# Softmax weights normalised in the exponent: row sums from the score chunks, and a dispatch in half steps

## The chip, the cores and the metric

The kernel runs on one core of a Trainium2 chip. The time is device microseconds of one execution of the whole program. Engines are named as in the profile: PE (TensorE) with PEld for its weight loads, DVE (VectorE), ACT (ScalarE), POOL (GpSimd) and SP (SyncE, which here only issues transfers).

## The reference

Sixteen batches of 256 rows by 512 columns, `x`, and as many of a context, pass four residual layers; each begins with a layer norm of `x`.

1. Cross attention over a latent of 128: `theta` from the context, `phi` and `g` from the normalised `x`, a softmax of `theta . phi`, the product with `g`, a norm over the whole product, relu, an output projection, and the context added.
2. A dense layer with a bias and eight LoRA experts, two of them chosen per row with softmax gates.
3. Attention of 8 heads of width 32 over the 512 columns: queries from the normalised `x`, keys and values from the context, `softmax(q . k / sqrt(32))`, times `gamma`.
4. A mixture of 64 experts with 8 per row and 128 x 2 slots per expert: `silu(gate) * up`, then down, weighted and added to the row.

## The kernel before, in words

**Stages.** Per batch there are three blocks of work, and after all batches an expert stage.

- *Preparation* ("prep"): layers 1 and 2 of a batch, and the stacks for layer 3. `xn0/xn1` normalise the input, `theta`, `phi`, `g`, `s0..s3` (scores and their exponentials with a row sum), `n0..n3` (division by that sum), `t0..t3` (transposes), `lat0..lat3`, `mean`, `o0/o1`, then `xn2`, `x0/x1` (transposes), `b..`, `f..` (dense layer), `lora`, `gates`. `k_hi/k_lo` and `q_hi/q_lo` split the keys and queries into a part that the fast matmul form represents and the rest, and SP loads them with DMAs as stacks of 96 rows.
- *The core* (layer 3): per batch 32 score chunks (head, 128 queries against 512 keys, L693) and 32 key chunks (head, 128 keys against 512 queries, L702). A score chunk goes to bank 2 or 3, where VectorE takes each query's maximum (L1222) and releases the bank. The 16 maxima columns of a group of four heads (a "quad", 16 chunks) are transposed, split, and written by SP into two more rows of the query stack, so that the key chunk (98 rows) comes out with the maximum already subtracted; ScalarE takes its exponential into `p_t` (L968). The weighted product with the values (L714) runs for four heads side by side. The softmax's denominators are column sums of `p_t` by products with ones (L729, L736): GpSimd first adds two of the four chunks (L1499). Then ScalarE takes logarithm and exponential for the inverse (L980, L984), VectorE multiplies (L1238) and adds to `x` (L1244).
- *Dispatch*: norm, router logits, top 8 and slot numbers of a batch's two halves; then GpSimd sends its rows by 16 indirect DMAs (L1511).
- *Experts*: 64 times load weights and rows (SP), transposes, three split products per tile, and an add into the output. Its weights lie in the memory of the earlier stages, so it starts when the last batch has its slot numbers; its row loads start when all rows are sent.

**What orders the work.** Every engine runs its instructions in the order of one list. `schedule` writes it from hand-set tables: an event stands at a time in slots, one slot per key chunk, 32 per batch. A table gives each step's offset: preparation from `PREPARE` slots ahead of its batch, dispatch from the batch's end, `send` with a step between its DMAs. Score chunks stand `LEAD * 4` slots ahead of their key chunks. The times only sort; waits on semaphores do the rest. Score chunks and key chunks use two banks each, the weighted product one, and three are shared by all other stages.

```
                e.activation(p_t[step % 2][:, h, :], psum[n % 2][:, :], ACT.Exp, scale=SCALE).then_inc(free[n % 2], 1)
...
                e.tensor_reduce(max_col[quad % 2][:, h, c:c + 1], psum[2 + n % 2][:, :], X, ALU.max,
                                negate=True).then_inc(free[2 + n % 2], 1)
...
                    for h in range(H4):
                        m = e.matmul(bank[h * DQ:(h + 1) * DQ, :], ones[:, 0:DQ], p_sum[:, h, :], start=True, stop=False)
```

## Time and profile before

| | |
|---|---|
| median of 3 runs | 1699.25 us (1697.72 to 1699.53) |
| the profiled execution | 1695.48 us, span 1693.7 us |
| PE busy | 1509.2 us (89%) |
| DVE busy | 1279.1 us (76%) |
| ACT busy | 989.6 us (58%) |
| POOL busy | 802.5 us (47%) |

Busy times are of the whole span; the stages differ, and windows show them one by one. Matmuls are pipelined and their ends are modelled. A group's row sums all instructions of one line and shape; "idle before" is the time that the engine stood still ahead of them, with what released it.

### The profile page before, as it was taken

What the parts mean: (1) busy time and instruction counts of PE and PEld (TensorE: products, weight loads), DVE (VectorE), ACT (ScalarE), POOL (GpSimd) and SP (SyncE); (2) the same over time, 40 slices, a digit from 0 to 9 for tenths busy, and PEclk for the clock granted to TensorE, in tenths of its full rate; (3) what the DMA queues carried; (4) which work ended last, traced back from release to release, by engine and by line L of the source; (5) the groups of instructions that cost most, each with busy time, mean ns of one, the idle gap of its engine ahead of it and who ended that gap; (6) DMA issues with size and microseconds to landing.
All of it is one profiled execution on the core that took longest, in us unless ns stands there. A gap on an engine that the chain in (4) does not pass through costs nothing. (4 is left out here: it accounts for less than half of the span.)

```text
span 1693.7 us, 25739 instructions
## 1 busy us (share of the span) xinstructions
PE 1509.2 (89%) x8528; PEld 977.7 (58%) x8528; DVE 1279.1 (76%) x2866; ACT 989.6 (58%) x1874; POOL 802.5 (47%) x893
## 2 busy tenths in 40 slices
PE   4889999999999999999999989716999999999970
PEld 2444454544544544544544544316999999999960
DVE  3476678778778778788788777335999999999950
ACT  3446666656656656656656644404777777776740
POOL 5122335565565565565565555762444444444450
PEclk9889999999999999999999998957999999999995
DMA  9968874544544534533523422126999999999969
GB/s 325 305 219 301 269 245 137 173 140 158 171 136 148 170 118 131 155 91 118 142 73 99 109 61 60 36 87 228 300 313 315 300 312 311 303 310 310 305 95 196
DMA packets 156099, 329.25 MB, mean 194 GB/s; under 512 B 28010, under 2 KB 38122, under 8 KB 154944
## 3 DMA queue, kind: packets, MB, share of 16 engines
q1 hardware_dynamic: 115968, 247.80, 44.2%
q0 software_dynamic: 40000, 79.82, 21.5%
q8 instruction: 68, 1.11, 0.3%
q14 instruction: 63, 0.52, 0.1%
HBM read 149.64 MB, written 173.21 MB: 191 GB/s over the span
## 5 line engine op out<-in xcount | busy, mean ns | idle before, releaser
L1222 DVE TENSOR_REDUCE max_col<-bank 128x1 f32<-128x512 f32 x512 | 340.7, 682 | 154.7 <-PE bank L693 152.2
L968 ACT ACTIVATE p_t<-bank 128x512 f32<-128x512 f32 x512 | 294.2, 597 | 226.3 <-PE bank L702 216.9
L1511 POOL DMA_INDIRECT slot_rows<-row,slot_i x256 | 266.7, 1042 | 106.6 <-issue 69.5
L702 PE MATMUL bank<-q_stack,k_stack 98*128 98x512 f32 x512 | 275.4, 540 | 9.7 <-ACT p_t L968 5.1
L1499 POOL TENSOR_TENSOR p_sum<-p_t 128x512 f32<-128x512 f32 x128 | 169.3, 1331 | 133.7 <-ACT p_t L968 131.8
L811 PE MATMUL bank<-x_slots_t_hi,gate_up_hi 128*128 128x256 f32 x768 | 228.0, 297 | 1.5 <-DVE x_slots_t_lo L1353 1.4
L813 PE MATMUL bank<-x_slots_t_lo,gate_up_hi 128*128 128x256 f32 x768 | 217.9, 284 | 0.0
L812 PE MATMUL bank<-x_slots_t_hi,gate_up_lo 128*128 128x256 f32 x768 | 217.4, 283 | 0.0
L693 PE MATMUL bank<-k_stack,q_stack 96*128 96x512 f32 x512 | 210.6, 412 | 4.8 <-DVE max_col L1222 4.4
L702 PEld LDWEIGHTS bank<-q_stack,k_stack 98*128 98x128 f32 x512 | 96.8, 190 | 195.7 <-issue 167.9
L1553 POOL DMA_INDIRECT out_rows<-y_slots,row_ids x64 | 102.0, 1594 | 155.7 <-ACT y_slots L1050 142.2
L1553 POOL DMA_INDIRECT out_rows_odd<-y_slots,row_ids x64 | 100.5, 1570 | 128.5 <-ACT y_slots L1050 119.2
L811 PEld LDWEIGHTS bank<-x_slots_t_hi,gate_up_hi 128*128 128x128 f32 x768 | 147.2, 192 | 4.6 <-DVE x_slots_t_lo L1353 1.8
L812 PEld LDWEIGHTS bank<-x_slots_t_hi,gate_up_lo 128*128 128x128 f32 x768 | 147.3, 192 | 2.3
L813 PEld LDWEIGHTS bank<-x_slots_t_lo,gate_up_hi 128*128 128x128 f32 x768 | 146.9, 191 | 0.0
L714 PE MATMUL bank<-p_t,v_t 128*32 128x512 f32 x1024 | 137.2, 608 | 0.2 <-DVE head_sb L1238 0.2
L1378 DVE TENSOR_TENSOR gate_up_lo<-gate_up,gate_up_hi 128x768 fp32r<-128x768 f32 x128 | 124.8, 976 | 12.5 <-issue 5.6
L693 PEld LDWEIGHTS bank<-k_stack,q_stack 96*128 96x128 f32 x512 | 98.1, 192 | 52.2 <-issue 29.0
L671 PE MATMUL bank<-base_w,x_t 128*128 128x512 f32 x256 | 126.1, 605 | 0.0
L1050 ACT ACTIVATE y_slots<-bank,x_slots 128x512 f32<-128x512 f32 x128 | 87.9, 687 | 51.6 <-PE bank L832 51.6
L797 PE MATMUL bank<-ident,x_slots 128*128 128x128 f32 x512 | 77.8, 275 | 38.7 <-DMA x_slots<-slot_rows 38.7
L1059 ACT CAST gate_up_hi<-gate_up 128x768 fp32r<-128x768 f32 x128 | 106.1, 831 | 9.3 <-DMA gate_up<-in_gate_up 9.3
(187 smaller groups left out, 3072.7 us busy)
## 6 DMA issues: line engine op xcount, KB each, us to landing
gate_up<-in_gate_up SPq DMA_DIRECT2D x64, 768.0 KB
slot_rows<-row SPq DMA_DIRECT2D x64, 577.0 KB, 8.0
x_slots<-slot_rows SPq DMA_DIRECT2D x64, 577.0 KB
k_stack<-prob SPq DMA_DIRECT2D x192, 128.0 KB, 4.2
down<-in_down SPq DMA_DIRECT2D x64, 384.0 KB, 8.7
q_stack<-x_t SPq DMA_DIRECT2D x128, 128.0 KB
out_rows_odd<-row SPq DMA_DIRECT2D x17, 512.0 KB, 5.8
x<-in_x SPq DMA_DIRECT2D x16, 512.0 KB, 3.9
```

Source lines behind the costliest of these rows:

```text
L671: e.matmul(bank[:, :], x_t[:, k, c, :], base_w[:, c, :], start=c == 0, stop=False)
L693: e.matmul(psum[2 + n % 2][:, :], q_st[b % 2][0:SK, head, c * P:(c + 1) * P], k_st[b % 2][0:SK, head, :], start=True, stop=True).then_inc( ...
L702: e.matmul(psum[n % 2][:, :], k_st[b % 2][0:SKM, head, j * P:(j + 1) * P], q_st[b % 2][0:SKM, head, :], start=True, stop=True).then_inc(fu ...
L714: m = e.matmul(psum[4][h * DQ:(h + 1) * DQ, :], v_t[b % 2][:, j, head + h, :], p_t[step % 2][:, h, :], start=j == 0, stop=j == C - 1)
L811: e.matmul(dst, gu_hi[nw][:, c, cols], xt_hi[e_ % 2][:, c, :], start=c == 0, stop=False)
L812: e.matmul(dst, gu_lo[nw][:, c, cols], xt_hi[e_ % 2][:, c, :], start=False, stop=False)
L813: m = e.matmul(dst, gu_hi[nw][:, c, cols], xt_lo[e_ % 2][:, c, :], start=False, stop=c == C - 1)
L968: e.activation(p_t[step % 2][:, h, :], psum[n % 2][:, :], ACT.Exp, scale=SCALE).then_inc(free[n % 2], 1)
L1222: e.tensor_reduce(max_col[quad % 2][:, h, c:c + 1], psum[2 + n % 2][:, :], X, ALU.max, negate=True).then_inc(free[2 + n % 2], 1)
L1499: e.tensor_tensor(p_sum[:, h, :], p_t[(step - 1) % 2][:, h, :], p_t[step % 2][:, h, :], ALU.add).then_inc(p_sum_ok, 1)
L1511: e.indirect_dma_start(out=slots_dram, in_=rows[b % 2][:, k, :], in_offset=None, out_offset=bass.IndirectOffsetOnAxis(ap=slot_i[b % 2][:, ...
L1553: e.indirect_dma_start(out=out_odd if e_ % 2 else out, out_offset=bass.IndirectOffsetOnAxis(ap=row_ids[e_ % NI][:, q, :].bitcast(U32), axi ...
```

## The change

- ScalarE takes the exponential of each score chunk too, with the negated maximum as bias, and the sum along the row as a second result (`score_chunk` on ScalarE, 512 in all). The score bank is released by this instead of by the maximum.
- Per quad, ScalarE takes the logarithm of the 16 sum columns (`ln`), VectorE subtracts it from the negated maximum (`shift`), and this goes the way that the maxima went. The key chunk's exponential is then the normalised weight. The column sums, GpSimd's additions, logarithm and exponential of 512 columns, and the multiplication by the inverse go; VectorE adds `gamma` times the product to `x` in one operation.
- The factor of the scores moves into the query's norm (`rstd4`).
- VectorE takes `n0..n3`, `xn0/xn1` and `xn40/xn41` over from ScalarE; GpSimd takes `k_hi` from ScalarE and `k_lo` from VectorE. ScalarE writes `q_hi` directly with the norm. GpSimd's split of the LoRA weights moves from ahead of `lat_rstd` to behind the first `rstd2`.
- The last batch is dispatched in two halves (17 steps instead of 16), and the last three steps have tables of their own (`_NEXT`, `_LAST`). Row and slot buffers are three instead of two.
- PE gets dummy products of the identity: five in each batch, 44 in the first preparation, and up to 24 ahead of a dispatch step after the last weighted product.
- All tables are new; 18 instead of 24 fills go ahead of the first key stack; score chunks lead by 24 slots instead of 20.

```
-PREPARE = 64
...
-WEIGHTED = 6.75
-LEAD = 5
-FIRST_FILLS = 24
+PREPARE = 68
+TENSOR = {"theta": 6, "phi": 6.5, "g": 12, "s0": 7, "t0": 14, "lat0": 15.5, "s1": 8.5, "t1": 14.75, "lat1": 17.75, "s2": 11.5, "t2": 15, "lat2": 18.25, "s3": 11.75, "t3": 16.25, "lat3": 19.5, "mean": 23, "o0": 28.5, "o1": 29, "x0": 33.5, "b00": 34.75, "b01": 35.5, "b02": 37, "b03": 37.25, "f0": 37.25, "x1": 34.25, "b10": 36.25, "b11": 36.5, "b12": 36.75, "b13": 36.75, "f1": 37.25, "lora": 35.75, "gated": 37}
+SCALAR = {"xn20": 32.75, "xn21": 33, "theta": 6.75, "phi": 6.75, "g": 13.25, "s0": 9.25, "t0": 14, "s1": 10.5, "t1": 14.25, "s2": 12, "t2": 15.5, "s3": 12.5, "t3": 16.5, "lat": 19.75, "relu": 26.75, "x0": 33.25, "x1": 33.75, "gate_exp": 35.5, "gated": 36, "q_hi0": 39, "q_hi1": 39.5}
+VECTOR = {"stats0": 4, "stats1": 4.75, "s0": 9, "r0": 10.75, "s1": 9, "r1": 11.25, "s2": 11.5, "r2": 12, "s3": 11.75, "r3": 12.5, "n0": 10.75, "n1": 11.5, "n2": 12.25, "n3": 12.5, "moments": 21.75, "mean": 23, "scale0": 25.5, "scale1": 26.25, "o0": 28, "on0": 28.25, "o1": 29.25, "on1": 31, "b0": 37.5, "bn0": 38, "b1": 37.75, "bn1": 38.75, "lora": 34.5, "lora2": 35, "gates0": 35.5, "gates1": 36, "q_lo0": 39.75, "q_lo1": 40.5, "xn0": 5.75, "xn1": 6, "xn40": 39, "xn41": 39.25}
+GPSIMD = {"rstd": 2.5, "res0": 6.5, "res1": 7.75, "k_hi0": 15.5, "k_hi1": 19.25, "lat_rstd": 20, "rstd2": 22, "rstd4": 35.75, "k_lo0": 18, "k_lo1": 25.25}
...
+SCALAR_OUT = {"x0": 36.75, "x1": 35.25, "exp": 39.5}
...
+GPSIMD_OUT = {"rstd": 2, "send": 45.5}
...
+VECTOR_TAIL = {"add": 2.25}
+TENSOR_MAX = {"max": 2.75}
+SCALAR_MAX = {"ln": 1.25, "max": 2.75}
+VECTOR_MAX = {"shift": 1.25, "max_lo": 4.25}
+SYNC_MAX = {"max": 8.25}
+SUMS = 0.75
...
+TENSOR_LAST = {"x0": 12.25, "x1": 15.75, "route": 20.25, "place": 25.75}
...
+VECTOR_LAST = {"stats0": 3.25, "stats1": 7.75, "rows0": 11.5, "rows1": 12.75, "peak": 16.25, "top0": 18.25, "top1": 18.25, "top2": 20.75, "place0": 20.75, "place1": 21.5, "place2": 25}
+GPSIMD_LAST = {"rstd": 22.5, "send": 38.75}
...
+SEND_STEPS = 2, 1, 1
+def halves_of(s, nbatch):
+    return (0, 1) if s < nbatch - 1 else (s - nbatch + 1,)
+WEIGHTED = 5.5
+LEAD = 6
+KEEP_BUSY = {"c0": 0, "c1": 0, "c2": 0, "c3": 0, "c4": 0, "c5": 0, "c6": 0, "c7": 0, "c8": 0, "c9": 0, "c10": 0, "c11": 1, "c12": 0, "c13": 0, "c14": 0, "c15": 1, "c16": 0, "c17": 0, "c18": 0, "c19": 0, "c20": 2, "c21": 0, "c22": 0, "c23": 0, "c24": 0, "c25": 0, "c26": 0, "c27": 0, "c28": 1, "c29": 0, "c30": 0, "c31": 0}
+START_BUSY = {"theta": 0, "phi": 8, "g": 2, "s0": 1, "t0": 1, "lat0": 0, "s1": 0, "t1": 4, "lat1": 0, "s2": 0, "t2": 0, "lat2": 0, "s3": 8, "t3": 0, "lat3": 0, "mean": 8, "o0": 1, "o1": 4, "x0": 5, "b00": 0, "b01": 0, "b02": 1, "b03": 0, "f0": 0, "x1": 0, "b10": 0, "b11": 0, "b12": 1, "b13": 0, "f1": 0, "lora": 0, "gated": 0}
+END_BUSY = {"x0a": 18, "x1a": 1, "routea": 17, "placea": 24, "x0b": 19, "x1b": 24, "routeb": 24, "placeb": 7}
+FIRST_FILLS = 18
...
-        if "add" in core and n // H4 % C == 1:
-            out.append((n + 1, 2, ("add", n)))
+        if "total" in core:
+            out.append((n - AHEAD + SUMS, 1, ("score", n)))
...
+    for s in range(B + 1):
+        ks = halves_of(s, B)
+        origin = SLOTS * min(s + 1, B) - (SLOTS // HALF if ks == (0,) else 0)
+        n = max(0, min(2, s - B + 3))
+        table, step = dispatch[n], SEND_STEPS[n]
+        for what, o in table.items():
+            if what[-1] in "01" and what[:-1] in ("x", "stats", "rows") and int(what[-1]) not in ks:
+                continue
+            if what == "out" and ks == (0,):
+                continue
+            for n in range(len(ks) * dims["TOPK"] if what == "send" else 1):
+                out.append((origin + o + n * step, 5, ("disp", s, what, n)))
...
+    NROW = 3
+    NSCORE = 2
...
+                bank = 2 + n % NSCORE
+                take(bank, n // NSCORE)
+                for _ in range(KEEP_BUSY.get(f"c{n % BC}", 0)):
+                    e.matmul(psum[bank][:, 0:P], ident[:, :], ident[:, :], start=True, stop=True)
...
-                elif what == "sums0":
-                    w.wait_ge(p_sum_ok, H4 * (quad + 1))
-                    for h in range(H4):
-                        m = e.matmul(bank[h * DQ:(h + 1) * DQ, :], ones[:, 0:DQ], p_sum[:, h, :], start=True, stop=False)
-                    m.then_inc(p_sum_read, 1)
-                elif what in ("sums2", "sums1"):
-                    step = C * quad + (C - 2 if what == "sums2" else C - 1)
-                    w.wait_ge(free[0], H4 // 2 * (step + 1))
-                    w.wait_ge(free[1], H4 // 2 * (step + 1))
-                    for h in range(H4):
-                        m = e.matmul(bank[h * DQ:(h + 1) * DQ, :], ones[:, 0:DQ], p_t[step % 2][:, h, :], start=False,
-                                     stop=what == "sums1")
-                    m.then_inc(done if what == "sums1" else sums_mid, 1)
+                bank, done = turn_of("tail", what, quad)
+                w.wait_ge(shift_ok, quad + 1)
+                cols = shift[quad % 2][:, :, :].rearrange("p h c -> p (h c)")
+                e.transpose(bank[0:H4 * C, 0:P], cols, ident[:, :]).then_inc(done, 1)
...
-                elif what in ("n0", "n1", "n2", "n3"):
-                    c = int(what[1])
-                    w.wait_ge(norm_ok, C * b + c + 1)
-                    e.activation(prob[:, c, :], prob[:, c, :], ACT.Copy, scale=exp_sum[:, c:c + 1]).then_inc(prob_ok, 1)
...
+            def score_chunk(n):
+                step, h = divmod(n, H4)
+                quad, c = divmod(step, C)
+                if c == 0 and h == 0 and quad >= 2:
+                    w.wait_ge(log_sum_ok, quad - 1)
+                w.wait_ge(score_max, n + 1)
+                e.activation(weights[n % 2][:, :], psum[2 + n % NSCORE][:, :], ACT.Exp, bias=max_col[quad % 2][:, h, c:c + 1],
+                             accum_out=sum_col[quad % 2][:, h, c:c + 1]).then_inc(free[2 + n % NSCORE], 1)
...
-                        w.wait_ge(p_sum_ok, H4 * quad + h + 1)
-                    elif j == C - 2:
-                        w.wait_ge(sums_mid, quad + 1)
-                    else:
-                        made("tail", "sums", quad)
-                e.activation(p_t[step % 2][:, h, :], psum[n % 2][:, :], ACT.Exp, scale=SCALE).then_inc(free[n % 2], 1)
+                e.activation(p_t[step % 2][:, h, :], psum[n % 2][:, :], ACT.Exp).then_inc(free[n % 2], 1)
...
+                if what == "ln":
+                    for i in range(NSCORE):
+                        w.wait_ge(free[2 + i], scores_before(i, C * H4 * (quad + 1)))
+                    if quad >= 2:
+                        w.wait_ge(shift_ok, quad - 1)
+                    e.activation(log_col[quad % 2][:, :, :], sum_col[quad % 2][:, :, :], ACT.Ln).then_inc(log_sum_ok, 1)
...
-                    e.activation(sum_sb[:, :], bank[:, :], ACT.Ln).then_inc(done, 1)
-                elif what == "expand":
-                    bank, n = use["tail", "sums", quad]
-                    w.wait_ge(free[bank], n + 1)
-                    e.activation(sum_sb[:, :], sum_sb[:, :], ACT.Exp, scale=-1.0).then_inc(inv_ok, 1)
...
+                elif what in ("n0", "n1", "n2", "n3"):
+                    c = int(what[1])
+                    w.wait_ge(norm_ok, C * b + c + 1)
+                    e.tensor_scalar(prob[:, c, :], prob[:, c, :], exp_sum[:, c:c + 1], None, ALU.mult).then_inc(prob_ok, 1)
...
+                e.tensor_reduce(max_col[quad % 2][:, h, c:c + 1], psum[2 + n % NSCORE][:, :], X, ALU.max,
+                                negate=True).then_inc(score_max, 1)
...
+                if what == "shift":
+                    w.wait_ge(log_sum_ok, quad + 1)
+                    if quad >= 2:
+                        made("tail", "max", quad - 2)
+                    e.tensor_tensor(shift[quad % 2][:, :, :], max_col[quad % 2][:, :, :], log_col[quad % 2][:, :, :],
+                                    ALU.subtract).then_inc(shift_ok, 1)
...
-                    e.scalar_tensor_tensor(out=head_sb[:, :], in0=psum[4][:, :], scalar=gamma1[:, 0:1], in1=sum_sb[:, :],
-                                           op0=ALU.mult, op1=ALU.mult).then_inc(pv_free, 1)
...
-                    e.tensor_tensor(xb[:, half, :], xb[:, half, :], head_sb[:, :], ALU.add).then_inc(x3_ok, 1)
...
+                    w.wait_ge(pv_done, C * (quad + 1))
+                    e.scalar_tensor_tensor(out=xb[:, half, :], in0=psum[PV][:, :], scalar=gamma1[:, 0:1], in1=xb[:, half, :],
+                                           op0=ALU.mult, op1=ALU.add).then_inc(x3_ok, 1)
...
+                elif what in ("k_hi0", "k_hi1"):
+                    k = int(what[4])
+                    w.wait_ge(ctx_in[b % 2], 16 * (b // 2 + 1))
+                    for c in range(C):
+                        made("prep", f"t{c}", b)
+                    e.tensor_copy(k_hi[:, k, :], cb[:, k, :]).then_inc(k_hi_ok, 1)
+                    if (b, k) == (1, 0):
+                        w.wait_ge(k_hi_ok, 2 * b + 1)
+                        ones_of_stack(1)
+                elif what in ("k_lo0", "k_lo1"):
+                    k = int(what[4])
+                    w.wait_ge(k_hi_ok, 2 * b + k + 1)
+                    e.tensor_tensor(k_lo[:, k, :], cb[:, k, :], k_hi[:, k, :].bitcast(F32), ALU.subtract).then_inc(
+                        k_lo_ok, 1)
...
+                    norm_rstd(row_mv, row_rstd, rstd4_ok, row_off, float(DQ) ** -0.5)
...
-                e.tensor_tensor(p_sum[:, h, :], p_t[(step - 1) % 2][:, h, :], p_t[step % 2][:, h, :],
-                                ALU.add).then_inc(p_sum_ok, 1)
```

## Rows read from the trace of the kernel before

**Rows 1.** Windows by stage: window, us, busy (instructions) of each engine, clock, DMA.

```profile
0.00:73.60 73.60, 47.20 (x141) 25.34 (x142) 24.45 (x67) 27.85 (x52) 27.09 (x47) 0.86 0.97 312
...
576.40:640.70 64.30, 62.20 (x321) 31.85 (x317) 51.17 (x128) 40.36 (x82) 36.09 (x42) 1.00 0.48 145
1028.40:1066.60 38.20, 35.39 (x206) 15.78 (x204) 28.95 (x60) 21.68 (x44) 25.18 (x24) 1.00 0.10 34
...
1090.20:1152.70 62.50, 11.23 (x61) 9.96 (x58) 17.25 (x68) 5.81 (x15) 39.77 (x41) 0.52 0.20 68
...
1165.00:1636.00 471.00, 470.97 (x3412) 444.90 (x3412) 449.53 (x814) 328.52 (x565) 203.05 (x186) 1.00 1.02 294
```

**Rows 2.** ScalarE's groups by line: busy us, mean ns of one, idle before and releaser.

```profile
L968 ACT ACTIVATE p_t<-bank 128x512 f32<-128x512 f32 x512 | 294.2, 597 | 226.3 <-PE bank L702 216.9 <-issue 5.3 <-POOL p_sum L1499 3.3
...
L902 ACT ACTIVATE prob<-prob,exp_sum 128x512 f32<-128x512 f32 x64 | 44.5, 718 | 0.9 <-DVE exp_sum L1125 0.9
...
L865 ACT ACTIVATE xn<-x,x_off,x_rstd 128x512 f32<-128x512 f32 x32 | 25.7, 808 | 36.5 <-POOL x_off L1436 36.5
...
L984 ACT ACTIVATE sum_sb<-sum_sb 128x512 f32<-128x512 f32 x32 | 21.2, 662 | 0.0
...
L941 ACT CAST prob<-ctx 128x512 fp32r<-128x512 f32 x32 | 19.7, 615 | 3.6 <-PE bank L622 1.7
```

**Rows 3.** VectorE's and GpSimd's groups by line, columns as in rows 2.

```profile
L1222 DVE TENSOR_REDUCE max_col<-bank 128x1 f32<-128x512 f32 x512 | 340.7, 682 | 154.7 <-PE bank L693 152.2 <-issue 2.0
...
L1499 POOL TENSOR_TENSOR p_sum<-p_t 128x512 f32<-128x512 f32 x128 | 169.3, 1331 | 133.7 <-ACT p_t L968 131.8 <-issue 0.5
...
L1244 DVE TENSOR_TENSOR x<-x,head_sb 128x512 f32<-128x512 f32 x32 | 37.2, 1161 | 0.1
...
L1238 DVE SCALAR_TENSOR_TENSOR head_sb<-bank,gamma,sum_sb 128x512 f32<-128x512 f32 x32 | 23.7, 741 | 17.6 <-remote 14.8 <-ACT sum_sb L984 2.8
...
L1148 DVE TENSOR_TENSOR prob<-ctx,prob 128x512 fp32r<-128x512 f32 x32 | 21.7, 680 | 0.0
...
L1261 DVE TENSOR_SCALAR row<-x,row_mv,row_rstd 128x512 f32<-128x512 f32 x32 | 19.3, 604 | 0.1
```

**Rows 4.** TensorE's timeline in mid-stage: start us, us, engine, line, operation.

```profile
648.83 1.07 PE L736 MATMUL bank<-p_t,ones 128*32 128x512 f32 x8
649.82 0.50 PE L702 MATMUL bank<-q_stack,k_stack 98*128 98x512 f32 x1
650.16 0.39 PE L693 MATMUL bank<-k_stack,q_stack 96*128 96x512 f32 x1
650.39 0.39 PE L702 MATMUL bank<-q_stack,k_stack 98*128 98x512 f32 x1
```

**Rows 5.** TensorE's groups of the column sums, columns as in rows 2.

```profile
L736 PE MATMUL bank<-p_t,ones 128*32 128x512 f32 x512 | 68.2, 604 | 2.6 <-ACT p_t L968 1.8 <-issue 0.8
...
L729 PE MATMUL bank<-p_sum,ones 128*32 128x512 f32 x256 | 35.0, 619 | 0.1
```

**Rows 6.** ScalarE's timeline: first batch's scores, and two key exponentials late.

```profile
18.42 0.68 ACT L897 ACTIVATE prob<-bank,neg_max 128x512 f32<-128x512 f32 x1
18.98 0.20 ACT L897 ACTIVATION_READ_ACCUMULATOR prob<-bank,neg_max 128x1 f32 x1
19.08 0.72 ACT L902 ACTIVATE prob<-prob,exp_sum 128x512 f32<-128x512 f32 x1
...
1070.45 1.08 ACT L968 ACTIVATE p_t<-bank 128x512 f32<-128x512 f32 x2 [2.82 <-PE bank L702]
```

**Rows 7.** SyncE's queue in the lead-in: start us, us, issue.

```profile
14.05 34.89 SPq L494 DMA_DIRECT2D slot_rows<-row  x24
```

**Rows 8.** The chain that ended last, between attention and experts: start us, us, what.

```profile
1125.32 0.97 POOL slot_rows L1511
1126.60 1.03 POOL slot_rows L1511
...
1152.71 3.87 DMA x_slots<-slot_rows
```

390 lines of the change are left out of this document (182 added, 208 removed), and 9 rows, old and new, of tables (SCALAR, TENSOR, VECTOR).

## The prediction, made before the changed kernel was run

> **What bounds the kernel now.** I read the windows by stage first, then one batch's groups, then the issue spacing inside them, then the chain at the end. The windows [rows 1] cut the span into four parts: a lead-in of 73.6 us until the first score chunk, sixteen batches of attention, a drain with the last dispatches, and an expert stage in which PE is busy 470.97 of 471 us. The change does not touch the expert stage; it can only start it earlier. The profiled execution took 1695.48 us, of which 1693.7 us are the span; the runs' median of 1699.25 us is 3.8 us above it. I sum against 1695.5 and add 3.8 at the end.
>
> A batch in mid-stage lasts 64.3 us [rows 1]: PE is busy 62.2, VectorE 51.2, ScalarE 40.4, GpSimd 36.1, at a granted clock of 1.00 (2.4 GHz). The reader should see that PE leaves 2.1 us idle, and that ScalarE, the engine which gets the new work, waits: its largest group, the key exponentials (L968), stood idle 226 us in front, 217 of them for PE's key matmul [rows 2]. The row maxima (L1222) are VectorE's largest group at 682 ns each [rows 3]. Busy matmuls are modelled, so I look at spacing too: two 512-column matmuls follow each other at 0.23 us (650.16, 650.39), and the eight instructions of one column-sum set keep the next matmul off for 0.99 us (648.83 to 649.82) [rows 4]. PE is issuing, not waiting.
>
> **The change, part by part.** One slot is one key chunk with the score chunk that goes with it; a batch has 32, so 2.01 us each now.
>
> *PE loses the sums.* 512 + 256 instructions [rows 5] are 96 sets of eight, six a batch: 6 x 0.99 = 5.9 us a batch [rows 4]. Steady batches get five dummy products of 128 columns, two instructions each; by the 0.23 us for 512 columns [rows 4] I bound one between 2 x 0.06 and 2 x 0.23 us, at most 2.3 us a batch, and take nothing because four of the five stand in slots where PE has least to do (below); if PE has no room there, they cost up to that. PE's work is then 62.2 - 5.9 = 56.3 us; with today's 2.1 us idle, 58.4.
>
> *ScalarE gets 32 exponentials a batch with a bias column and a row sum.* The same form runs in the first stage: started at 18.42, its accumulator read at 18.98, next instruction at 19.08, so 0.66 us; a key exponential repeats after 1.08 - 0.60 = 0.48 us [rows 2, 6]. That adds 32 x 0.66 = 21.1 us. It loses four normalisations (0.72), two input normalisations (0.81), two casts of the context (0.62), two logarithms and two exponentials of 512 columns (0.66 each, the logarithm taken at the same), and the query cast, which merges with its normalisation (2 x 0.62): 2.9 + 1.6 + 1.2 + 2.6 + 1.2 = 9.5 us [rows 2]. With 0.5 us for the small logarithms, 40.4 + 21.1 - 9.5 + 0.5 = 52.5 us.
>
> *VectorE* gets eight scalings of 512 columns at 0.60 (4.8 us) and two small subtractions (taken at 0.2 each); it loses two context subtractions (0.68), two products with the inverse sums (0.74), and its two additions turn from 1.16 into the same form as that product, 0.74 [rows 3]: 51.2 + 4.8 + 0.4 - 1.4 - 1.5 - 0.8 = 52.7 us, hidden under PE's 56 as long as it comes evenly. Here a price is unsure. The two-input addition L1244 means 1.16 us, though the product L1238 of the same size, which reads PSUM, takes 0.74 [rows 3]. *A rule speaks to this:* the Trainium skill, "SBUF — State Buffer", section "SBUF: two separate sides", says that VectorE and GpSimd hold one pair of ports exclusively, so an operation that needs it waits for the other engine's whole instruction. The L1244 row agrees with it. By it the eight new scalings may each wait for a GpSimd instruction; that is an estimate of up to 8 x 1.3 us more, and VectorE's 52.7 would become up to 63. By the row, L1261 is such a scaling, with GpSimd sending beside it, and its mean of 0.60 already holds what it waits [rows 3]; this price stands.
>
> *GpSimd* loses eight additions of 1.33 (10.6 us) and gets two casts and two subtractions, each bounded by that 1.33 from above and by nothing from below: 36.1 falls to 31 or less [rows 1, 3]. Behind them on its queue stand the dispatch's sends and the rstd steps. SP's key-stack loads wait for k_lo, now behind rstd2 on GpSimd; that load is due most of a batch before its first use, so I cost it at nothing; if it came later than the query stack, the batch's first score on PE would wait by the difference.
>
> *So no engine exceeds 56.3 us, but not in the same slots.* The new PE table has no products between the last lat3 (19.5) and x0 (33.5) except the statistics and o0, o1: 14 light slots. PE needs 14 x (2 x 0.23 + 0.25) = 10 us there plus some 2.2 for these (0.9 us for a full-width product, by the set in [rows 4]), 12.2. ScalarE needs 14 x (0.66 + 0.48) = 16 us plus lat, relu and two normalisations at some 0.7, so 18.8. The score chunk's bank is now released by ScalarE, and two banks let PE run only two chunks ahead, so PE cannot fill those slots with later work. PE's dense rest is 56.3 - 12.2 = 44.1. Then a batch lasts 44.1 + 18.8 = 62.9, or 65.0 with today's idle added in full; if ScalarE's excess hides behind the dense slots, 58.4. Both ends stay in the range; I take the middle, 61.7, since the light slots follow one another but the exponentials there wait on nothing else. Against 64.3 that is 2.6 us for each of 15 intervals between batches: 39 us.
>
> *Where the stall goes.* What is late next is the score exponential: it waits for VectorE's maximum, and behind it on ScalarE stands the next key exponential, for which the weighted product on PE waits.
>
> *Last batch.* Its 32 score chunks have no next batch's preparation beside them: 38.2 us, PE 35.4 [rows 1]. ScalarE needs 32 x 1.14 = 36.5 us plus dispatch and keys' tail; I add 3 us (0 to 6).
>
> *Lead-in.* 18 instead of 24 fills go ahead of the first key stack on SP: 24 took 34.9 us [rows 7], so that queue is 8.7 us earlier. But the first score waits for the query stack at the end of a chain over all engines, and GpSimd's split of the LoRA weights and one memset now stand ahead of its second k_lo. The clock is 0.86 there [rows 1], some 20 us at the half level of 1.2 GHz; 44 dummies are to hold it up, which can give back some of PE's doubled times and costs where they stand ahead of a ready product. I take -4 us (0 to -9).
>
> *The end of attention.* Before: last score chunk at 1066.6, last row sent and expert rows loaded from 1152.7, which is 86.1 us, with GpSimd busy 39.8 of the last 62.5 [rows 1, 8]. Its sends come every 1.28 us (1125.32, 1126.60) [rows 8]. From the moment batch 13 is routed there are 48 of them, 61.4 us, before and after the change, since the new tables still put batch 13's behind the last scores. What goes is the gap: before, batch 15's routing came after everything else; now its first half is routed early and only the second half's chain remains, its rstd queued behind batch 14's sends on GpSimd and covered by the first half's eight sends (10.2 us). I take 5.5 us for routing batch 13 after the last score, 61.4, 7 for what of the second half's chain (some 13 to 17 us, with 24 dummies ahead of its router product) the sends do not cover, and 2: 76. That is -10 us (-3 to -15).
>
> *Sum:* -39 + 3 - 4 - 10 = -50; 1695.5 - 50 = 1645.5, and 3.8 more: **1649 us.**
>
> **Rivals.**
> 1. *PE's cut comes off whole.* ScalarE's excess hides, a batch takes 58.4: 15 x 5.9 = 88 us, with the ends 99: **1600 us** (1590 to 1625). For it: ScalarE's 52.5 is under 58.4, and its waits are for PE. Against it: two banks.
> 2. *Waits, not PE, set the batch.* If the 62.2 us were only the pipeline's picture, taking products out would shorten nothing: 64.3 stays, the ends give 11: **1688 us.** For it: PE's weight loads are busy only 31.9 of 64.3 us [rows 1]. Against it: the back-to-back spacing in [rows 4]. *The page beside it:* the Trainium skill, "Perfetto Trace Analysis", section "Identifying the Most-Contended Engine", calls the matmul row's busy share a poor measure and wants weight loads' share instead; by that rule VectorE at 80% leads here. The spacing rows speak against it, the 31.9 us for it.
> 3. *Slower: the score ring.* A score bank now passes PE, VectorE and ScalarE (0.23 + 0.68 + 0.66 and three hand-overs) before its next chunk, with each engine in order: whatever holds VectorE, such as the router's run of small operations, holds ScalarE and then PE. If it adds 3 us to the middle forecast's 62.9 a batch takes 66: 25 us more, less 11: **1713 us.** It decides from 65.0 on (64.3 + 11 / 15). For it: VectorE 52.7 and ScalarE 52.5 leave a sixth each. Against it: 1.6 us of ring against two slots of 3.9.
> 4. *The clock.* PE idle in the light slots (12.2 of 18.8) resembles the lead-in (47.2 busy of 73.6), where 0.86 was granted [rows 1]. If the dense part starts at 1.2 GHz for 4 us in each batch, 2 us go: near **1680 us**.
>
> **How the numbers follow.** The forecast (61 to 63.5 a batch, 1632 to 1676) has 0.45, rival 1 0.24, rival 2 0.12, rival 3 0.13, rival 4 0.06. The range runs from a little above rival 1's end, 1592, to 1700, which leaves out rival 3 and the best tenth of rival 1. About 0.2% (3.4 us) is what a measurement of this kernel tells from no change. Faster: 0.45 + 0.24, 0.08 of rival 2 and 0.04 of rival 4, 0.81; within: 0.05; slower: 0.14.
>
> **What would show it.** In the windows of a mid batch: length near 61.7, PE some 56 to 57 busy, ScalarE 52 to 53, VectorE 52 to 53. In the groups: no L729 or L736 work; a new ScalarE group of 512 at 0.68 with its accumulator reads; VectorE's additions near 0.74. In the waits: PE or its weight loads waiting for the score exponential inside the light slots, which today's list lacks. At the end: 48 sends, the last eight after a short gap, rows loading some 76 us after the last score. I am wrong if PE's idle stays at 2 us (rival 1), if the batch stays at 64 with PE idle by 8 (rival 2), if VectorE's maxima show up as what ScalarE waits for in most slots (rival 3), or if the clock of a mid batch is under 0.97 (rival 4).

## The result, and the profile after

The changed kernel takes 1722.06 us (median of six, 1719.89 to 1725.42) beside 1698.6 us for the kernel before on the same chip: 1.014 times as long [1.0126, 1.0154]. It is slower; 1649 was forecast.

Windows of the changed kernel by stage: lead-in, batch 0, a middle batch, the last batch's 32 scores, from there to the row loads, experts. Columns: window, its length, busy time (instructions) of PE, PEld, DVE, ACT and POOL in this order, granted clock, DMA share, GB/s.

```profile
0.00:76.00 76.00, 53.20 (x217) 33.08 (x217) 32.10 (x77) 19.32 (x38) 25.84 (x46) 0.92 0.76 242
76.00:139.60 63.60, 52.26 (x174) 29.45 (x174) 43.25 (x96) 39.46 (x98) 14.09 (x19) 0.83 0.80 247
583.60:646.50 62.90, 60.03 (x281) 31.73 (x281) 50.20 (x134) 52.30 (x134) 27.84 (x36) 1.00 0.49 146
1031.90:1087.30 55.40, 44.77 (x169) 20.12 (x167) 30.31 (x73) 40.42 (x102) 20.67 (x23) 0.75 0.12 38
1087.30:1178.50 91.20, 55.73 (x335) 38.21 (x334) 24.88 (x110) 20.29 (x47) 51.01 (x54) 0.76 0.16 52
1178.50:1719.30 540.80, 481.38 (x3456) 453.68 (x3456) 457.26 (x826) 335.44 (x575) 214.98 (x196) 0.94 1.00 282
```

The same cuts of the kernel before, where [rows 1] has none: batch 0, the last 32 scores, the stretch behind them.

```profile
74.20:128.60 54.40, 47.26 (x176) 25.83 (x179) 39.68 (x89) 25.89 (x51) 12.40 (x20) 0.91 0.76 242
1028.40:1065.90 37.50, 34.69 (x198) 15.62 (x196) 28.29 (x58) 20.98 (x43) 24.59 (x23) 1.00 0.10 34
1065.90:1152.70 86.80, 31.23 (x180) 15.66 (x179) 25.39 (x102) 19.13 (x40) 58.26 (x59) 0.66 0.16 54
```

The spans differ by 25.6 us: lead-in +1.8, batch 0 +9.1, batches 1 to 14 together -7.5, last batch +17.9, the stretch behind it +4.4, the experts -0.2. ScalarE's load of a middle batch came out as forecast (52.3 us), VectorE's a little below it (50.2); TensorE's did not: it shows 60.0 us busy, where 56 to 57 were forecast. The batch became 0.5 us shorter on average, and 1.0 to 1.3 in most batches (63.0 to 63.3). The loss is at the ends.

Groups of the changed kernel, with their mean in ns and the idle time ahead of them:

```profile
L960 ACT ACTIVATE weights<-bank,max_col 128x512 f32<-128x512 f32 x512 | 357.6, 699 | 53.6 <-DVE max_col L1237 42.7 <-issue 7.4
L960 ACT ACTIVATION_READ_ACCUMULATOR weights<-bank,max_col 128x1 f32 x512 | 108.9, 213 | 0.0
L970 ACT ACTIVATE p_t<-bank 128x512 f32<-128x512 f32 x512 | 310.1, 607 | 40.3 <-PE bank L728 14.9 <-remote 13.3 <-issue 11.5
L1131 DVE TENSOR_SCALAR prob<-prob,exp_sum 128x512 f32<-128x512 f32 x64 | 30.9, 483 | 1.2
L715 PE MATMUL bank<-ident 128*128 128x128 f32 x160 | 34.4, 315 | 10.6 <-ACT weights L960 10.4
L788 PE MATMUL bank<-ident 128*128 128x128 f32 x280 | 42.4, 302 | 8.8 <-issue 8.7
L719 PE MATMUL bank<-k_stack,q_stack 96*128 96x512 f32 x512 | 233.4, 456 | 33.7 <-ACT weights L960 23.0 <-issue 6.6 <-DMA q_stack<-x_t 2.6
```

The key exponentials' idle time fell from the 226 us of [rows 2] to 40. TensorE's score products now wait for the score exponential, which no row of before could show. The dummies are two lines, two instructions each: 160 instructions among the chunks, 280 in the lead-in and at the end (44 products and 96; the other 38 of the end's table belong to steps that come ahead of the last weighted product, or to no step).

One middle batch cut into five, the kernel before (32 chunks as 4, 12, 8, 4, 4) and the changed one (4, 12, 8, 4, 4):

```profile
576.40:584.30 7.90, 7.65 (x52) 4.01 (x48) 5.74 (x20) 5.67 (x12) 2.01 (x3) 1.00 0.65 209
584.30:600.70 16.40, 14.88 (x75) 6.53 (x74) 14.03 (x24) 10.42 (x20) 11.56 (x11) 1.00 0.32 109
600.70:613.50 12.80, 12.47 (x66) 5.66 (x66) 10.55 (x19) 7.82 (x16) 6.34 (x9) 1.00 0.28 95
613.50:630.80 17.30, 17.30 (x71) 9.54 (x71) 12.24 (x38) 9.26 (x18) 8.35 (x13) 1.00 0.52 144
630.80:640.70 9.90, 9.90 (x62) 6.12 (x61) 8.63 (x29) 7.19 (x20) 7.83 (x7) 1.00 0.77 219
```

```profile
583.60:591.20 7.60, 7.05 (x46) 4.67 (x46) 6.59 (x28) 7.59 (x21) 2.90 (x4) 1.00 0.55 140
591.20:607.40 16.20, 15.38 (x71) 7.18 (x69) 14.15 (x33) 15.29 (x39) 11.99 (x14) 1.00 0.58 200
607.40:624.80 17.40, 16.25 (x75) 8.57 (x76) 9.94 (x26) 13.43 (x35) 8.57 (x11) 1.00 0.38 123
624.80:638.70 13.90, 13.56 (x51) 6.53 (x50) 11.87 (x31) 8.20 (x19) 4.38 (x8) 1.00 0.44 115
638.70:646.50 7.80, 7.80 (x44) 4.78 (x43) 7.66 (x18) 7.80 (x25) 0.00 (x0) 1.00 0.61 145
```

This is the view to read. ScalarE (fourth busy time) is busy 7.59 of 7.60, 15.29 of 16.2 and 7.80 of 7.80 us: in 31.6 of the 62.9 us it has next to nothing left, though over the batch it shows 52.3. Before, it was never above 73% in a part. TensorE (first busy time) is as full in two of these three parts, 15.38 and 7.80 us, so the view does not tell which of the two sets the time there; the shortened exponential below does.

### The profile page after: what moved, and what is told of

It reads as the page before. It is cut to its first block and busy times, and to the rows that moved or that the text cites. A ratio compares the mean times of both kernels' runs of the same rounds, so it can differ in the third digit from the quotient of the medians.

```text
span 1719.3 us, 25747 instructions
## 1 busy us (share of the span) xinstructions
PE 1532.1 (89%) x8199; PEld 1018.0 (59%) x8199; DVE 1280.7 (74%) x2972; ACT 1185.0 (69%) x2706; POOL 675.3 (39%) x799
## 5 line engine op out<-in xcount | busy, mean ns | idle before, releaser
L1237 DVE TENSOR_REDUCE max_col<-bank 128x1 f32<-128x512 f32 x512 | 347.8, 685 | 145.0 <-PE bank L719 117.1
L960 ACT ACTIVATE weights<-bank,max_col 128x512 f32<-128x512 f32 x512 | 357.6, 699 | 53.6 <-DVE max_col L1237 42.7
L970 ACT ACTIVATE p_t<-bank 128x512 f32<-128x512 f32 x512 | 310.1, 607 | 40.3 <-PE bank L728 14.9
L728 PE MATMUL bank<-q_stack,k_stack 98*128 98x512 f32 x512 | 289.9, 568 | 12.9 <-ACT p_t L970 6.5
L1544 POOL DMA_INDIRECT slot_rows<-row,slot_i x256 | 257.3, 1005 | 90.1 <-issue 71.2
L719 PE MATMUL bank<-k_stack,q_stack 96*128 96x512 f32 x512 | 233.4, 456 | 33.7 <-ACT weights L960 23.0
L728 PEld LDWEIGHTS bank<-q_stack,k_stack 98*128 98x128 f32 x512 | 100.3, 197 | 136.9 <-issue 91.2
L1455 POOL TENSOR_SCALAR row_rstd<-row_mv 128x2 f32<-128x2 f32 (+1 forms) x49 | 9.1, 187 | 433.8 <-DVE row_mv L1110 433.7
L740 PE MATMUL bank<-p_t,v_t 128*32 128x512 f32 x1024 | 147.8, 651 | 0.8 <-ACT p_t L970 0.8
```

Source lines behind the costliest of these rows:

```text
L719: e.matmul(psum[bank][:, :], q_st[b % 2][0:SK, head, c * P:(c + 1) * P], k_st[b % 2][0:SK, head, :], start=True, stop=True).then_inc(full[ ...
L728: e.matmul(psum[n % 2][:, :], k_st[b % 2][0:SKM, head, j * P:(j + 1) * P], q_st[b % 2][0:SKM, head, :], start=True, stop=True).then_inc(fu ...
L740: m = e.matmul(psum[PV][h * DQ:(h + 1) * DQ, :], v_t[b % 2][:, j, head + h, :], p_t[step % 2][:, h, :], start=j == 0, stop=j == C - 1)
L960: e.activation(weights[n % 2][:, :], psum[2 + n % NSCORE][:, :], ACT.Exp, bias=max_col[quad % 2][:, h, c:c + 1], accum_out=sum_col[quad % ...
L1544: e.indirect_dma_start(out=slots_dram, in_=rows[b % NROW][:, k, :], in_offset=None, out_offset=bass.IndirectOffsetOnAxis(ap=slot_i[b % NRO ...
```

## The experiments

All in one table, in us: median, ratio to the kernel before on the same chip (1698.6 to 1701.8) with its interval, then from the profile the first score's maximum, batch 0, the mean of batches 2 to 13, the last 32 scores, and from there to the row loads (each cut where a batch's first maximum starts, or the last one's last).

```
                     median   ratio [interval]            lead-in  b0    middle  last  behind
before               1698.6   1                           74.2    54.4   64.29   37.5   86.8
changed              1722.06  1.014  [1.0126, 1.0154]     76.0    63.5   63.75   55.4   91.2
e1_third_of_sums     1709.54  1.0069 [1.0047, 1.009]      72.8    55.6   65.17   41.4   86.5
e2_load_back         1793.16  1.0551 [1.053, 1.0571]      74.3    73.1   68.17   56.7   90.7
e2_extra_exp         1815.76  1.069  [1.0672, 1.0708]     73.7    66.1   71.54   48.5   87.0
e3_exp_off_ring      1772.69  1.0395 [1.0364, 1.0425]     76.5    58.6   68.90   43.8   86.6
e4_norms_dve         1710.15  1.0057 [1.0035, 1.0079]     76.8    54.4   65.35   37.3   86.4
e4_norms_act         1753.07  1.0306 [1.0279, 1.0333]     72.4    66.7   67.30   57.1   76.4
e1_short_exp         1690.45  0.9952 [0.9936, 0.9967]     74.9    61.3   61.93   50.9   91.6
e1_no_dummies        1718.29  1.0119 [1.0101, 1.0138]     69.2    65.0   64.77   55.5   77.2
e2_keep_only         1703.09  1.0029 [1.0015, 1.0043]     68.4    64.8   63.81   55.8   76.5
e1_dummy_last_batch  1728.79  1.0183 [1.0162, 1.0204]     74.8    66.0   63.76   61.9   91.2
e2_whole_steps       1747.6   1.0301 [1.0278, 1.0324]     74.6    66.8   63.56   54.4  117.5
e3_half_steps        1704.66  1.0007 [0.9992, 1.0022]     77.3    55.9   64.45   39.6   87.2
e3_half_steps_fills  1699.02  0.9978 [0.9963, 0.9993]     72.9    55.6   64.43   38.3   88.1
e4_fills18           1696.01  0.9974 [0.9961, 0.9987]     73.1    55.6   64.39   39.4   87.2
e4_fills12           1702.7   1.0003 [0.999, 1.0016]      69.8    55.6   64.63   39.2   87.0
```

### TensorE's cut by itself

```diff
-  ... ones[:, 0:DQ], p_sum[:, h, :], start=True, stop=False)
+  ... ones[:, 0:DQ], p_sum[:, h, 0:8], start=True, stop=True)
+  nc = T if what == "sums1" else 8      # "sums2" too over 8 columns
```

> The kernel before with two of the three parts of the column sums cut to 8 of 512 columns on TensorE (the row sums are then those of the last quarter of the rows alone); nothing is added on any engine. It prices what TensorE's cut is worth by itself. By the prediction's first rival (the cut counts whole, 2/3 of 5.9 us per batch): about 3.9 us per batch, 1640 us in all. By the middle batches of the changed kernel (0.5 to 1.3 us per batch for the whole cut): 1685 to 1695 us. If a less dense TensorE loses its clock in batch 0 or the last batch here too: no gain or a loss there, up to 10 us.

Slower by 0.7%, so both prices missed; of the loss of clock that the third case allowed at the ends (+1.2 us in batch 0, +3.9 in the last), some came in the middle batches too (+0.9). The middle of a batch, in order the window of before (in the cut above) and this one:

```profile
606.20:619.70 13.50, 13.18 (x66) 6.37 (x66) 10.64 (x19) 7.85 (x16) 6.43 (x9) 0.87 0.26 83
619.70:637.00 17.30, 17.30 (x71) 9.55 (x70) 12.27 (x38) 9.24 (x18) 8.39 (x13) 1.00 0.50 131
```

The first took 12.80 at a clock of 1.00. Here a stretch at 1.2 GHz (607.6 to 611.0) falls into it, and one like it into each of the batches 2 to 13; before, TensorE's queue had the removed sets at that place and none of these batches had one. The last batch lost 3.9 us with two longer ones. The rest of the batch did not move: 17.3 us stayed 17.3. So taking two sets out at the start of a batch gave about 0.3 us (7.9 to 7.6), and where the other two stood the clock took more back than they gave. An estimate: 3.4 us at half rate cost at most 1.7, and this part grew by 0.7, so those two sets were worth at most 1.0.

```diff
+  if n % H4 == 0 and n // H4 % C != 3:      # ahead of a score product of the changed kernel
+      for g in range(H4):
+          e.matmul(psum[bank][g * DQ:(g + 1) * DQ, :], ones[:, 0:DQ], base_w[:, 0, :], start=True, stop=True)
```

> The changed kernel with TensorE's former load put back and nothing else: ahead of three of every four groups of score products, four products in the shape of the old column sums (constant inputs of 512 columns into the score bank that the score product then overwrites). Nobody reads them, so they cost TensorE's time alone, and ScalarE keeps its new work. Theory A2 (the clock fell because TensorE lost dense work in the stretches without preparation; the small dummies of the first experiment were no such work): with it back the last batch falls from 55.4 us to 40 to 44, at a clock of 0.9 or more, batch 0 from 63.5 to 55 to 58, the middle batches go from 63.0 to about 64.3, and the whole stays within 10 us of 1722 or falls to 1705. If the clock goes with other things (theory B, the router's steps in the last batch; or ScalarE's pace, which leaves TensorE waiting all the same): the last batch stays at 52 us or more, the middle batches cost 1 to 3 us more each, the whole 1735 to 1765.

The load put back costs 4.4 us per middle batch, not 1 to 3, and the ends don't recover (batch 0 73.1, last 56.7). So in the changed kernel TensorE's time seems to count, nearly by the 5.9 us of [rows 4]. But this load stands behind the wait for a free score bank and ahead of the score product, which the old sums did not, so it also makes the score ring longer; what each of the two costs was not run apart. The load does not keep the last batch fast. Theory A2 falls.

### ScalarE's new work by itself

```diff
-  negate=True).then_inc(free[2 + n % 2], 1)
+  negate=True).then_inc(score_max, 1)
+  w.wait_ge(score_max, n + 1)               # on ScalarE, in the changed kernel's place
+  e.activation(weights[n % 2][:, :], psum[2 + n % 2][:, :], ACT.Exp, scale=0.0, accum_out=...).then_inc(free[2 + n % 2], 1)
```

> The kernel before with ScalarE's new work and nothing else of the change: a second exponential of 512 columns with its accumulated sum on every score bank, which is released by it instead of by VectorE's maximum; its result is not used (it takes a scale of zero), and the column sums stay on TensorE. ScalarE goes from 40.4 to about 54.5 us per batch. If ScalarE's pace and the longer score ring are what costs: batch 0 from 54.4 to 60 us or more, the last batch from 37.5 to 42 to 50 us, the middle batches from 64.3 to 65 to 67 us, in all 1720 to 1745. If ScalarE has room, and the loss is TensorE's missing load (theory A2): middle batches within 1 us of 64.3, last batch below 41 us, in all 1699 to 1712.

7.2 us per middle batch, +11.7 in batch 0, +11.0 in the last: both ends as by ScalarE's pace, the middle batches and the whole beyond the range of either theory, on the same side.

```diff
-  e.activation(weights[n % 2][:, :], psum[2 + n % 2][:, :], ACT.Exp, scale=0.0, ...).then_inc(free[2 + n % 2], 1)
+  e.activation(weights[n % 2][:, :], base_w[:, 0, :], ACT.Exp, scale=0.0, ...)    # bank freed by the maximum
```

> As the kernel before with the extra exponential, which took 71.5 us per middle batch, 66.1 in batch 0 and 48.5 in the last, but the exponential reads a constant array instead of the score bank, waits for no maximum, and the bank is released by VectorE's maximum as in the kernel before. ScalarE's added time stays (some 20 us per batch); only its place in the score ring goes. Theory R (the ring: a score bank held through PE, VectorE and ScalarE in turn, so that TensorE's in-order queue stands): middle batches come back to 64.3 to 66 us, the last one to 38 to 41, the whole to 1700 to 1725. Theory S (ScalarE's time itself): middle batches stay at 70 to 72 us, the last at 46 or more, the whole 1800 to 1820.

A middle batch of each, and the last 32 scores of each:

```profile
564.20:635.70 71.50, 66.05 (x318) 31.91 (x317) 53.99 (x129) 57.39 (x147) 35.92 (x42) 1.00 0.44 134
1137.90:1186.40 48.50, 43.13 (x198) 17.27 (x196) 29.44 (x59) 38.33 (x104) 27.73 (x26) 0.89 0.06 18
```

```profile
546.00:614.60 68.60, 65.57 (x317) 31.51 (x317) 53.82 (x129) 58.26 (x147) 35.74 (x42) 0.98 0.47 138
1099.40:1143.20 43.80, 40.07 (x198) 17.09 (x195) 29.99 (x58) 38.19 (x103) 26.57 (x25) 0.88 0.07 21
```

Between R and S: of the 7.2 us 4.6 are ScalarE's time and 2.6 the ring; in the last batch 6.3 and 4.7; in batch 0 4.2 and 7.5. (Off the ring the exponential also reads SBUF instead of a bank, at a mean of 645 ns for 618, which the split takes in.) ScalarE is busy 57 of 71.5 us, and still 17 us more of it cost 7. Two parts of a middle batch show why, the twelve chunks after its first four and the eight after these, in the ring and then off it (before: 16.4 and 12.8 us, in the cut above):

```profile
572.10:590.60 18.50, 16.75 (x74) 6.47 (x74) 15.18 (x24) 15.82 (x42) 11.74 (x12) 1.00 0.30 104
590.60:607.00 16.40, 13.85 (x65) 5.80 (x66) 10.76 (x20) 12.44 (x32) 6.30 (x9) 1.00 0.26 91
```

```profile
760.90:779.40 18.50, 15.95 (x75) 6.21 (x74) 14.68 (x24) 17.58 (x46) 11.56 (x12) 1.00 0.18 60
779.40:792.60 13.20, 12.90 (x66) 5.38 (x66) 10.67 (x21) 10.43 (x26) 6.28 (x9) 1.00 0.27 87
```

The twelve chunks grow by 2.1 us either way; off the ring ScalarE is busy 17.58 of 18.50 there. The eight grow by 3.6 us in the ring, with ScalarE at 12.44 of 16.40, and by 0.4 off it. So ScalarE's time costs where ScalarE is full, and the bank's longer way costs where it is not.

```diff
-  e.tensor_scalar(prob[:, c, :], prob[:, c, :], exp_sum[:, c:c + 1], None, ALU.mult)         # VectorE
+  e.activation(prob[:, c, :], prob[:, c, :], ACT.Copy, scale=exp_sum[:, c:c + 1])            # ScalarE
```

> The changed kernel without the dummies of the lead-in and the end (1703.1 us, middle batches 63.8), with the four normalisations of the first stage back on ScalarE, at the places that VectorE had for them. If ScalarE sets part of the middle batch there: 0.8 to 2.5 us more per batch, 1715 to 1740. If it does not (TensorE's remaining work sets it): within 0.4 us per batch, 1698 to 1709.

3.5 us per batch, above the range in each batch and in the whole: more than the 2.9 us of work put back. The first four chunks of a middle batch without and with it:

```profile
578.80:586.50 7.70, 7.22 (x46) 4.62 (x45) 6.85 (x27) 7.66 (x22) 2.95 (x4) 1.00 0.64 161
```

```profile
535.60:546.80 11.20, 8.74 (x57) 5.81 (x57) 7.48 (x26) 10.84 (x32) 4.90 (x6) 1.00 0.47 127
```

Most of it is lost in these four chunks, where ScalarE was full already: 2.9 of the 3.5 us by the means over batches 2 to 13, and 0.8 in the twelve chunks after them. The same move the other way, on the kernel before:

```diff
-  e.activation(prob[:, c, :], prob[:, c, :], ACT.Copy, scale=exp_sum[:, c:c + 1])            # ScalarE
+  e.tensor_scalar(prob[:, c, :], prob[:, c, :], exp_sum[:, c:c + 1], None, ALU.mult)         # VectorE
```

> The kernel before with the four normalisations of the first stage on VectorE instead of ScalarE (the changed kernel's form, the former places in the order), nothing else. ScalarE loses 2.9 us per batch, VectorE gains 2.4. If ScalarE's time is priced at every place as the extra exponential's was (7.2 us per batch for some 17 us more busy, 0.4 us for each): 1.0 to 1.5 us per batch less, 1677 to 1685 in all. If ScalarE's time counts only where the score exponential made it the slower engine: middle batches within 0.4 us of 64.3, 1693 to 1702. If VectorE's share of the ring is the tighter one: up to 2 us per batch more, to 1730.

1.1 us per batch slower, which only the last of the three cases allowed. A batch's last four chunks take 11.4 instead of 9.8 us, the first four 7.4 instead of 7.9 (medians over batches 2 to 13). In the former VectorE is now full (third busy time; it was 8.63 of 9.90):

```profile
639.10:650.50 11.40, 10.99 (x72) 6.45 (x74) 11.13 (x32) 6.96 (x19) 7.67 (x7) 1.00 0.82 229
```

TensorE shows 10.99 us there, so VectorE is not the only full engine. The move is a loss alone and a gain only beside the new exponentials.

```diff
-  e.activation(weights[n % 2][:, :], psum[...][:, :], ACT.Exp, ...);  ... sum_col ..., ACT.Ln)
+  e.activation(weights[n % 2][:, 0:64], psum[...][:, 0:64], ACT.Exp, ...);  ... sum_col ..., ACT.Identity)
```

> The changed kernel, but each score exponential runs over 64 of its 512 columns (so the row sums are partial) and the log is replaced by a plain pass, so the shift is another number; all the waits, tables and dummies stay. ScalarE's busy time per batch falls from 52.3 to about 37 us. Theory A (ScalarE paces the stretches where no preparation stands beside the chunks, about 1.2 us per chunk where TensorE needs about 0.9, and TensorE, left waiting, loses its clock and is then the bound at half rate): the last batch's 32 scores come back from 55.4 us to 37 to 40 us, at a granted clock near 1.0 instead of 0.75, batch 0 from 63.5 to 55 or less, and the whole to about 1690 us. Theory B (the delay comes from the new places of the router's steps in the in-order queues): the last batch stays at 52 to 56 us and the whole within 8 us of 1722. Theory C (ScalarE's pace alone, with no part of the clock): the last batch gains only what 1.2 against 1.17 us per chunk can give, 2 us.

31.6 us in all: 1.8 us per middle batch, 4.5 in the last (at a clock of 0.77), 2.2 in batch 0. The total is that of theory A, the last batch is not: it stays slow with a ScalarE that is busy 29.6 of 50.9 us. A middle batch, cut like those above:

```profile
568.30:575.20 6.90, 6.90 (x47) 4.57 (x46) 6.63 (x28) 6.37 (x22) 2.68 (x4) 1.00 0.61 153
575.20:590.40 15.20, 14.30 (x71) 7.00 (x69) 14.10 (x34) 10.98 (x38) 12.52 (x14) 1.00 0.53 194
590.40:608.00 17.60, 16.01 (x75) 8.84 (x76) 9.90 (x29) 11.02 (x37) 8.59 (x11) 1.00 0.41 133
608.00:621.90 13.90, 13.46 (x50) 6.44 (x49) 11.88 (x32) 6.73 (x18) 4.38 (x8) 1.00 0.41 108
621.90:629.60 7.70, 7.70 (x43) 4.84 (x42) 7.55 (x17) 6.56 (x26) 0.00 (x0) 1.00 0.62 148
```

By the medians over batches 2 to 13, the first four chunks fall from 7.6 to 7.3 us and the next twelve from 16.3 to 15.1; the other three parts do not move. So the exponential's length counts in the first sixteen chunks of a batch alone. In the last four, where it showed 7.80 of 7.80, taking 1.2 us off it gave nothing: TensorE shows 7.70 of 7.70 us there without it.

### The dummies

```diff
-KEEP_BUSY = {... "c11": 1, ... "c15": 1, ... "c20": 2, ... "c28": 1, ...}
-START_BUSY = {... "phi": 8, ... "s3": 8, ... "mean": 8, ...}
-END_BUSY = {"x0a": 18, ... "placea": 24, ... "x1b": 24, "routeb": 24, "placeb": 7}
+KEEP_BUSY, START_BUSY, END_BUSY = {}, {}, {}
```

> The changed kernel with none of the dummy products on TensorE (the five per batch among the chunks, those of batch 0's preparation and the 134 behind the last weighted product). If the dummies hold the clock up (theory A): the last batch and the router's last chain get longer, and the whole is 5 to 15 us above 1722. If they are themselves the delay (rival D: each sits in TensorE's queue ahead of work that others wait for): the whole falls by 5 to 15 us, most of it between the last key product and the last send. If they do neither: within 3 us of 1722.

Only 3.8 us less, because two effects cancel; the next run parts them (the second and third table empty, the first kept):

> The changed kernel with the five dummies per batch among the chunks kept, and those of batch 0's preparation and of the end left out. From the kernel with none: its first score chunk came at 69.2 instead of 76.0 us and its last router took 41.6 instead of 55.5 us behind the last exponential, while its middle batches took 64.8 instead of 63.75 us. If these are three separate prices: 7 and 14 us less than the changed kernel and the middle batches of it, 1700 to 1706. If the end's dummies do buy something (a last batch or experts at a higher clock): 1708 to 1718.

1703.09, as three separate prices give it. Its lead-in and its stretch behind the last score:

```profile
0.00:68.40 68.40, 43.96 (x129) 21.51 (x130) 31.48 (x78) 18.57 (x37) 25.88 (x46) 0.88 0.85 268
1082.80:1159.30 76.50, 31.13 (x143) 14.54 (x142) 25.17 (x109) 20.26 (x47) 51.32 (x54) 0.61 0.19 61
```

The dummies of the lead-in cost 7.6 us in this pair (76.0 to 68.4) though the clock was 0.92 with them and 0.88 without. But a lead-in varies from execution to execution: the changed kernel's is 74.3 to 76.0 us in the five profiles of the table that have these dummies and 68.4 to 72.4 in the three that have not, so they cost some 2 to 8. Those at the end cost 14.7 (91.2 to 76.5) at 0.76 and 0.61. The higher clock did not pay for them. The five among the chunks are worth 15 us (1718.29 to 1703.09): without them, ten of the batches 2 to 13 had a stretch at 1.2 GHz of 3.4 or 10.2 us, with them three had one of 3.4. Most batches without such a stretch take 63.0 us with them and without.

```diff
-  for _ in range(KEEP_BUSY.get(f"c{n % BC}", 0)):
+  for _ in range(KEEP_BUSY.get(f"c{n % BC}", 0) if n < BC * (B - 1) else 1):
```

> The changed kernel with one dummy product ahead of every score product of the last batch (instead of five in it); nothing else is different. Theory A: TensorE's gaps of the last batch are filled, its clock stays at 1.0 for longer, and the last batch's 55.4 us fall to 40 to 46 us, the whole to 1706 to 1714. If the clock has no part in it (theories B and C), 27 more dummies of about 0.25 us only add work: the last batch stays at 55 us or grows by up to 6, the whole to 1722 to 1729.

Theory A missed: 61.9 us, just above the upper end of the others. Dummies do not mend the last batch.

### Half steps and fills

```diff
-    return (0, 1) if s < nbatch - 1 else (s - nbatch + 1,)
+    return 0, 1
-        n = max(0, min(2, s - B + 3))
+        n = 0
```

> The changed kernel without half steps: every batch's router runs whole and by the table that the first fourteen use, the last batch's too, so the steps of the last two routers stand behind the last chunk, as in the kernel before; the dummies at the end stay in number. If the routers' steps among the last batch's chunks made its 32 scores slow (theory B): the last batch comes back from 55.4 us to 38 to 44 us and the end behind it grows from 91 us to 100 or more, the whole 1715 to 1730. If not (theories A, A2, C): the last batch stays at 50 us or more, the end grows all the same, the whole 1732 to 1750.

The last batch stays at 54.4 us: the router's steps in it are not what makes it slow, theory B falls.

```diff
-SEND_STEP = 2
+SEND_STEPS = 2, 1, 1
+TENSOR_NEXT = ...          # as in the change, each offset + 3.5
...
+    for s in range(B + 1):
+        ks = halves_of(s, B)
```

> The kernel before with one part of the change alone: the last batch's router in two half steps with three row buffers, and the changed kernel's two tables for the last two batches' routers, every place in them 3.5 slots later (the second addition of an attention half, on which they wait, comes that much later here); no dummies, no new exponentials, column sums as before. From the kernel without half steps against the changed one (1747.6 against 1722): the end gets 25 us shorter, or more without dummies: 1665 to 1680 us, with the middle batches at 64.3 us. If the gain exists only where TensorE's sums are gone: 1690 to 1700.

No gain, against either price: 87.2 us behind the last score against 86.8. The kernel before, with its own order at the end, was as good; the 117.5 us of the whole steps were presumably the price of tables made for middle batches, which no run shows by itself.

With `FIRST_FILLS = 18` instead of 24, on the half steps and on the kernel before, and with 12 on the latter:

> The one before, with 18 instead of 24 fills ahead of the first key stack on SyncE. If the fills held the first score chunk up: it comes at 68 to 70 us instead of 74.2, as in the changed kernel without dummies (68.4 and 69.2), and the whole is 4 to 6 us below the kernel with half steps alone. If the new tables and the norms on VectorE made those 6 us: no difference, within 2 us.

> The kernel before with 18 instead of 24 fills ahead of the first key stack on SyncE, nothing else. If the fills hold the first score chunk up: it comes 4 to 6 us earlier than 74.2 us and the whole is 4 to 6 us below the kernel before, some 1694. If something else on the lead-in's chain ends later: within 2 us of it.

> The same with 12 fills ahead. If the key stack's place on SyncE sets the first score chunk all the way: another 4 to 6 us, some 1689. If with 18 another chain (the query stack at the end of the lead-in) already ends last: the same as with 18, within 2 us.

18 fills give 5.6 us on the half steps and 5.8 on the kernel before, which makes 1696.01 the fastest time here of a kernel that leaves nothing out. On the half steps the first score comes 4.4 us earlier (77.3 to 72.9); on the kernel before the profile has it only 1.1 us earlier (73.1), and its execution, at 1699.62 us, was the second longest of ten, so where the 5.8 us arise is not shown. With 12 the first score comes at 69.8 us, but batches 1 and 2 take 66.8 and 69.5 us instead of 61.8 and 67.2 with 18: perhaps fills that leave the lead-in meet the loads of the next batches; that was not tested.

### The last batch

Score products of the changed kernel and the maxima that read them, in the last batch:

```profile
1047.87 0.63 PE L719 MATMUL bank<-k_stack,q_stack 96*128 96x512 f32 x1
...
1049.00 0.76 PE L719 MATMUL bank<-k_stack,q_stack 96*128 96x512 f32 x1
...
1050.57 0.69 DVE L1237 TENSOR_REDUCE max_col<-bank 128x1 f32<-128x512 f32 x1 [4.00 <-remote]
1051.18 0.74 DVE L1258 SCALAR_TENSOR_TENSOR x<-bank,gamma,x 128x512 f32<-128x512 f32 x1
1054.08 0.69 DVE L1237 TENSOR_REDUCE max_col<-bank 128x1 f32<-128x512 f32 x1 [2.16 <-remote]
```

The product issued at 1047.87 reached VectorE at 1050.57, the one of 1049.00 at 1054.08, 2.7 and 5.1 us later; the median over all maxima that waited is 0.44. There are four such places between 1050 and 1062, with 11.5 us of idle VectorE. In its last batch the kernel before has one (1.7 us); the kernels made from it have one to three, those made from the changed kernel two to five. They stand in or next to stretches at 1.2 GHz. What holds the products, no row shows.

## Why the prediction was wrong

By the profiled executions 1645.5 us were forecast and 1721.2 measured. Of the 76 us between them, batches 1 to 14 make 29, the last batch 15, the end 14, batch 0 12 and the lead-in 6.

- **Middle batches** (1 to 14: forecast -36 us, measured -7.5). The split into 14 light slots and a dense rest held: its own sum was 62.9 us, and most batches took 63.0 to 63.3. An estimate by part takes the maxima of score chunks 8 and 22 as the ends of the light slots:

```profile
534.60:554.60 20.00, 18.05 (x81) 7.72 (x80) 16.14 (x31) 19.00 (x49) 9.57 (x14) 1.00 0.33 113
554.60:597.60 43.00, 42.05 (x200) 24.09 (x199) 34.12 (x102) 33.40 (x87) 18.32 (x24) 1.00 0.59 168
```

  That is 20.0 us for 18.8 and 43.0 for 44.1. The step that failed is the next one, the middle between 58.4 and 65.0 us. Its lower end had TensorE's work at 56.3 and ScalarE's excess hidden behind the dense slots. TensorE shows 60.1 us, 18.1 of them in the light slots where 12.2 were forecast (how much of this is waiting, modelled ends do not tell), and 42.1 of 43.0 in the dense rest, which leaves no room to hide anything. Even with the exponential cut to 64 columns and ScalarE at 41.7 us a batch took 61.3, so the 58.4 was not to be had. Five of the batches 2 to 13 took 1.3 to 2.5 us more than 63.0, three of them with a stretch at 1.2 GHz, which makes 63.75 on average.
- **What the two halves of the change are worth.** Of TensorE's 5.9 us the load put back cost 4.4, beside the new exponentials and in their ring. The exponentials were priced at 3.3 us (61.7 over the 58.4 of rival 1) and take 7.2 alone on the kernel before, 2.6 of them by the bank's longer way.
- **Batch 0** (forecast -2.6 us, measured +9.1) was counted as a middle one. The extra exponential alone costs 11.7 there, 7.5 of them by its place in the ring; with 64 columns in place of 512 the changed kernel gets back only 2.2.
- **VectorE's scalings** were priced at 0.60 us by [rows 3]; L1131 took 0.48, and 0.58 in `e4_norms_dve`, where GpSimd is busy 36 us of a batch instead of 28. The further 1.3 us each that the prediction drew from the Trainium skill, "SBUF — State Buffer", section "SBUF: two separate sides", did not show, and this was no term that decided.
- **Lead-in and end** (forecast -4 and -10 us, measured +1.8 and +4.4): the step that failed is the dummies' price. Among the chunks nothing was right (they return more than they cost). Without those of the lead-in, the three profiles give -1.8 to -5.8. Without those at the end, 76 us from the last score to the row loads were forecast and 76.5 measured, in part by luck: the 48 sends did follow one another at 1.28 us, the first of them 7.1 us after the last score (5.5 forecast), but of the 7 us for the second half's chain only 0.5 came, and 4.7 in gaps among batch 13's own sends instead. With the dummies the sends stood still ahead of each half of the last batch, for 11.1 and 7.4 us from one to the next; without them these steps take 2.0 and 1.8.
- **Last batch** (forecast +3, measured +17.9): 36.5 us of ScalarE beside 38.2 were read as fitting. The exponential alone gives +11.0 on the kernel before. The step that failed is this: the exponential costs in both its time (6.3 of the 11.0) and its place in the ring (4.7). The other 7 us or so go with late products and a clock of 0.75; that is not shown to be a cause, as more load (56.7), dummies (61.9) and a shorter exponential (50.9) all left it slow, and it stays open.
- **Rival 3**, the score ring, had the sign, and on the kernel before the ring's cost is measured. Its place it had wrong: middle batches stayed under its 65.0 us, and only 84 of the 512 score exponentials waited for their maximum; the ring is the larger part of the loss in batch 0 (7.5 of 11.7) and the smaller in the last batch. **Rival 1** is refuted by the cut sums and by the shortened exponential (61.3 us a batch, not 58.4). **Rival 2** is borne out in part on the kernel before, where four of the six sets were worth at most 1.3 us of their 3.9 (the 0.3 and the estimate of 1.0 above); its batch of 64 us with 8 of them idle on TensorE did not come. **Rival 4** was placed in the middle batches of the change; the five dummies keep it out of most of them.
- Beside the clock: the Trainium skill, "TensorE: Matmul & The Clock Gate", section "A second HAM failure mode: psum-queue depth-cycling", describes, for a bf16 kernel, a TensorE that goes through PSUM banks in turn with short waits and swings between both rates. Batch 0 and the last batch agree with it (0.83 and 0.75, in stretches of 3.4 to 13.7 us, with score products waiting for the exponential); the cut sums show the same fall with no longer ring.
- What the other moved pieces (logarithms, context casts, GpSimd's additions, the new tables) give was not run one by one: by difference from +7.2 and -4.4 to the measured -0.5, some 3 us per batch, if the prices add up. That they do is not shown: the normalisations alone are worth 3.5 in the changed kernel and cost 1.1 on the kernel before.

## What to carry to other kernels

Compare engines within parts of a stage, not over it: an engine at 83% of a batch can be full in half of it. Then ask whether another is full there too: 2.9 us put on ScalarE where it was the fullest cost 3.5, and 1.2 us taken off it where TensorE was full as well gave nothing. Price a dummy product like any instruction on the chain it stands in; here it paid only between dense products. Before removing work from the busiest engine, take it out of the old kernel alone and time that.

## What the hardware showed that was not expected

- Less work on TensorE made the kernel before slower (1.0069): a stretch at 1.2 GHz appeared in each of the batches 2 to 13 where removed products had stood, and none had been there.
- A product's result can come 2.7 to 5.1 us after its issue, against 0.44 as a rule, with later products already issued.
- The accumulated sum of an exponential is a second instruction of 213 ns; the next one starts 0.10 us behind its start (1032.40 and 1032.50 in the last batch).
